# A new issue plan for a two-layer graph and expert network: other planned times, the same instructions

## The diff under test

Only numbers of the plan differ: the lags of the first layer, of the combine, of attention (unpaired and paired) and of the last norm, the places of GpSimd's reciprocal roots (`POW`, `PAIRED_POW`), and the starts and step lengths of the clocks. No instruction, size, buffer or semaphore is changed.

```diff
--- before.py
+++ after.py
@@ -292,12 +292,12 @@
 
 
 
-    lag = dict(load=-1.49, stats=0.04, meanvar=0.06, var_eps=0.49, neg_mean=1.35, xln=1.6, adj_turn=0.86, adjT=0.96,
-               agg=2.01, aggT=2.19, quad=2.83, prod=2.85, hid_ps0=2.39, ss=2.98, sumsq=3.03, x_b2=3.39, hid_ps1=3.35,
-               spread=3.05, rms=3.45, hid0=3.64, hid1=3.7, silu0=4.03, silu1=4.05, out=4.49, x=4.74, gate_stats=4.86,
-               gate_meanvar=4.88, gate_var_eps=4.98, gate_neg_mean=5.23, gate_xln=5.48, gate_turn=5.73, gate_xT=5.77,
-               gate_sum=6.01, logits=6.07)
-    POW = 0.37
+    lag = dict(load=-1.53, stats=0.04, meanvar=0.06, var_eps=0.33, neg_mean=1.19, xln=1.86, adj_turn=1.08, adjT=1.35,
+               agg=1.99, aggT=2.2, quad=2.8, prod=2.82, hid_ps0=2.48, ss=2.98, sumsq=3.0, x_b2=3.27, hid_ps1=3.36,
+               spread=3.02, rms=3.46, hid0=3.55, hid1=3.7, silu0=3.93, silu1=4.1, out=4.52, x=4.72, gate_stats=4.86,
+               gate_meanvar=4.88, gate_var_eps=5.02, gate_neg_mean=5.16, gate_xln=5.48, gate_turn=5.69, gate_xT=5.77,
+               gate_sum=6.01, logits=6.05)
+    POW = 0.42
     POW_OF = dict(x=1, rms=3, gate=5)
     DEPTH = 7
 
@@ -1104,7 +1104,7 @@
 
 
 
-    lag = dict(sum0=0.23, sum1=0.4, stats=0.81, meanvar=1.02, var_eps=1.1, powers=1.13, neg_mean=1.45, xln=1.73)
+    lag = dict(sum0=0.46, sum1=0.64, stats=0.89, meanvar=1.01, var_eps=1.03, powers=1.26, neg_mean=1.55, xln=1.81)
     RING = 4
 
     def __init__(self, sem, sb, c, xs, kept, route, experts, layer):
@@ -1234,18 +1234,18 @@
 
 
 
-    lag = dict(adj_load=-0.3, turn=0.37, xT=0.59, xp=0.87, xpT=0.89, A=1.01, squares=1.12, positive=1.34, leaky=1.49,
-               penalty=1.64, spread=2.14, score=2.16, masked=2.25, neg_max=2.33, exp=2.5, e_turn=2.66, inv_sum=2.69,
-               eT=2.93, out=3.51, h=3.53, h_exp=3.74, t=3.9, x=3.97, gate_stats=4.09, gate_meanvar=4.46,
-               gate_var_eps=4.48, gate_neg_mean=4.67, gate_xln=4.93, gate_turn=5.16, gate_xT=5.26, gate_sum=5.39,
-               logits=5.42)
-    paired_lag = dict(adj_load=-0.94, turn=0.53, xT=0.54, xp=0.63, xpT=0.64, A=0.83, squares=0.89, positive=0.98,
-                      leaky=1.11, penalty=1.23, spread=1.27, score=1.29, masked=1.39, neg_max=1.41, exp=1.54,
-                      e_turn=2.61, inv_sum=2.89, eT=2.79, out=3.14, h=3.16, h_exp=4.59, t=4.66, x=4.76,
-                      gate_stats=4.78, gate_meanvar=4.9, gate_var_eps=4.91, gate_neg_mean=5.13, gate_xln=5.36,
-                      gate_turn=5.55, gate_xT=5.58, gate_sum=5.87, logits=5.89)
-    POW = 0.54
-    PAIRED_POW = 0.04
+    lag = dict(adj_load=-0.64, turn=0.37, xT=0.69, xp=0.86, xpT=0.87, A=0.97, squares=1.12, positive=1.35,
+               leaky=1.51, penalty=1.93, spread=2.14, score=2.15, masked=2.23, neg_max=2.31, exp=2.48, e_turn=2.83,
+               inv_sum=2.75, eT=2.9, out=3.51, h=3.53, h_exp=3.73, t=3.89, x=3.99, gate_stats=4.36,
+               gate_meanvar=4.42, gate_var_eps=4.45, gate_neg_mean=4.64, gate_xln=4.77, gate_turn=5.23, gate_xT=5.26,
+               gate_sum=5.4, logits=5.42)
+    paired_lag = dict(adj_load=-0.81, turn=0.53, xT=0.54, xp=0.61, xpT=0.63, A=0.82, squares=0.93, positive=0.98,
+                      leaky=1.13, penalty=1.17, spread=1.26, score=1.28, masked=1.39, neg_max=1.43, exp=1.54,
+                      e_turn=2.6, inv_sum=2.76, eT=2.66, out=3.14, h=3.23, h_exp=4.62, t=4.68, x=4.73,
+                      gate_stats=4.84, gate_meanvar=4.97, gate_var_eps=4.99, gate_neg_mean=5.14, gate_xln=5.36,
+                      gate_turn=5.55, gate_xT=5.57, gate_sum=5.78, logits=5.89)
+    POW = 0.58
+    PAIRED_POW = 0.03
     PLACE = dict(mag=0, gate=2)
     DEPTH = 5.5
     NEG_SLOPE = -0.2
@@ -1566,8 +1566,8 @@
 
 
 
-    lag = dict(first=1.27, moe=1.48, stats=1.57, meanvar=1.88, var_eps=1.96, x_beta=0.37, powers=2.31, neg_mean=2.38,
-               normed=2.54, scaled=2.81, result=2.83, store=3.11)
+    lag = dict(first=1.18, moe=1.44, stats=1.65, meanvar=1.82, var_eps=1.98, x_beta=0.35, powers=2.37, neg_mean=2.39,
+               normed=2.58, scaled=2.79, result=2.83, store=3.17)
     RING = 4
 
     def __init__(self, sem, sb, c, w, xs, kept, route, experts, layer, out_dram, B):
@@ -1744,18 +1744,18 @@
 
 
 
-MLP = (-18.3, 7.99, 2.99)
-ROUTE = ((100.1, 2.39), (181.08, 1.99), (256.95, 0.71), (644.55, 1.53), (837.65, 1.1), (947.39, 2.71),
-         (1034.19, 0.92))
-SCATTER = ((164.67, 2.13), (248.42, 1.58), (311.55, 1.49), (684.15, 1.49), (864.05, 1.48), (1030.26, 1.02),
-           (1177.05, 2.1))
-TILES = ((251.35, 1.48), (391.32, 2.94), (548.43, 3.57), (787.24, 2.32), (960.82, 1.79), (1177.94, 1.62),
-         (1243.55, 1.65))
-GATHER = ((400.76, 7.7), (541.26, 10.79), (759.06, 8.86))
-COMBINE = ((415.76, 7.63), (555.23, 13.91), (778.73, 10.47))
-ATTENTION = ((434.54, 15.51, 13.97, 12.09), (621.61, 15.78, 16.32, 11.34), (811.21, 11.56, 13.4, 8.54))
+MLP = (-18.19, 8.0, 2.97)
+ROUTE = ((100.37, 2.41), (181.05, 1.99), (262.48, 0.74), (673.69, 1.47), (866.09, 1.09), (989.78, 2.61),
+         (1069.94, 0.87))
+SCATTER = ((168.74, 2.05), (253.48, 1.58), (351.38, 1.84), (716.61, 1.49), (893.62, 1.85), (1062.42, 1.25),
+           (1223.26, 1.88))
+TILES = ((250.94, 1.87), (419.96, 2.94), (577.4, 3.57), (815.12, 2.11), (991.67, 1.79), (1233.72, 1.62),
+         (1299.33, 1.66))
+GATHER = ((428.4, 8.25), (570.34, 10.19), (789.07, 10.18))
+COMBINE = ((443.97, 7.7), (583.75, 13.86), (811.86, 9.38))
+ATTENTION = ((463.51, 15.51, 13.97, 12.11), (650.66, 15.78, 16.32, 11.23), (839.15, 11.56, 13.4, 9.04))
 WEIGHTS = 262.0
-LAST = ((947.26, 8.07), (1208.74, 6.48), (1274.96, 6.67), (1314.98, 5.8))
+LAST = ((972.81, 8.9), (1263.58, 6.59), (1329.64, 5.77), (1403.41, 5.75))
 
 
 class Plan:
```

## The program it belongs to

```python
def reference(x, adj, ...):
    x = x + _L0_gnn_ref(_layernorm(x, axis=-1), adj, ...)
    x = x + _L0_ffn_ref(_layernorm(x, axis=-1), ...)   # top 2 of 8 experts, GELU, hidden 512
    x = x + _L1_gnn_ref(_layernorm(x, axis=-1), adj, ...)
    x = x + _L1_ffn_ref(_layernorm(x, axis=-1), ...)   # top 2 of 16 experts, ReLU, hidden 256, then a layer norm
    return x
...
def _L1_gnn_ref(x, adj, W_a, bias):
    Xp = jnp.einsum('bnf,fo->bno', x, W_a)
    A = jnp.einsum('bno,bmo->bnm', Xp, Xp)
    mag = jnp.linalg.norm(A, axis=2, keepdims=True)
    A = A / (mag * jnp.swapaxes(mag, 1, 2))
    e = jnp.where(A >= 0, A, NEG_SLOPE * A)
    att = jnp.where(adj > 0, e, MASK_VAL)
    att = jax.nn.softmax(att, axis=2)
    h = jnp.einsum('bnm,bmf->bnf', att, x) + bias
    return jax.nn.elu(h)
```

## Baseline

| | before |
|---|---|
| median of 3 runs | 1110.75 us (1108.59 to 1113.13) |
| the profiled execution's own time | 1108.59 us |
| its span in the profile | 1106.0 us |
| PE busy | 919.8 us (83%) |
| PEld busy | 828.6 us (75%) |
| DVE busy | 692.5 us (63%) |
| ACT busy | 684.6 us (62%) |
| POOL busy | 647.0 us (58%) |
| instructions in the profile | 28003 |

### Profiler output for the unedited kernel

One profiled execution on the slowest core, in us unless ns is written; L12 is line 12 of the kernel. 1 busy time (PEld: TensorE's weight loads), 2 busy tenths in 40 slices (PEclk: granted clock), 3 DMA queues, 4 the chain that ended last, 5 costly groups with the idle time before them and its releaser, 6 DMA issues.

```text
span 1106.0 us, 28003 instructions
## 1 busy us (share of the span) xinstructions
PE 919.8 (83%) x6619; PEld 828.6 (75%) x6619; DVE 692.5 (63%) x2848; ACT 684.6 (62%) x2093; POOL 647.0 (58%) x670
## 2 busy tenths in 40 slices
PE   6999999998997999878998887988867877877800
PEld 4999788888997999868888786877757766766600
DVE  4888888874321475456578456689678763266654
ACT  2555655556553577777877775777767764666621
POOL 2332248877777571044542766767866677766673
PEclk9999999999998999989999995999999998999955
DMA  6556244537886885344675633766435775878721
GB/s 185 203 206 223 77 123 132 131 98 224 243 246 184 238 250 160 112 136 135 177 202 150 179 122 89 201 178 180 150 111 157 218 231 175 237 202 230 218 76 51
DMA packets 216252, 189.11 MB, mean 171 GB/s; under 512 B 32289, under 2 KB 184865, under 8 KB 215969
## 3 DMA queue, kind: packets, MB, share of 16 engines
q1 hardware_dynamic: 199712, 153.75, 47.8%
q0 software_dynamic: 16384, 33.59, 10.4%
HBM read 130.82 MB, written 56.43 MB: 169 GB/s over the span
## 4 chain that ended last, share of the span: by engine, by line
PE 49%; issue 18%; POOL 14%; DVE 7%; ACT 6%; DMA 1%; SPq 1%; ACTq 1%; DVEq 1%; POOLq 0%
PE bank L1002 17%; PE bank L994 15%; POOL x_rows L1098 6%; PE bank L476 2%; PE bank L417 2%; POOL l_y L1627 2%; PE bank L984 2%; PE bank L1397 2%; POOL a_powers L397 2%; ACT e_hidT L1058 2%; PE bank L440 1%; POOL c_powers L1365 1%; PE bank L1423 1%; PE bank L231 1%; POOL m_y L1140 1%
## 5 line engine op out<-in xcount | busy, mean ns | idle before, releaser
L994 PE MATMUL bank<-e_xT,e_W 128*128 128x128 f32 x1944 | 282.9, 282 | 13.2 <-ACT e_xT L1042 3.2
L994 PEld LDWEIGHTS bank<-e_xT,e_W 128*128 128x128 f32 x1944 | 252.7, 196 | 19.9 <-issue 9.5
L1058 ACT ACTIVATE e_hidT<-bank,b_b 128x128 f32<-128x128 f32 x596 | 170.8, 373 | 108.5 <-PE bank L994 107.4
L1002 PE MATMUL bank<-b_W,e_hidT 128*128 x1192 | 168.6, 285 | 9.9 <-ACT e_hidT L1058 7.3
L1002 PEld LDWEIGHTS bank<-b_W,e_hidT 128*128 128x128 f32 x1192 | 147.4, 194 | 16.7 <-issue 13.0
L1058 ACT ACTIVATE e_hidT<-bank,d_b 128x128 f32<-128x128 f32 x376 | 118.1, 366 | 64.8 <-PE bank L994 62.5
L1098 POOL DMA_INDIRECT x_rows<-kept,d_slot x128 | 127.8, 998 | 48.1 <-issue 35.3
L1002 PE MATMUL bank<-d_W,e_hidT 128*128 x752 | 131.3, 298 | 27.7 <-issue 14.2
L1627 POOL DMA_INDIRECT l_y<-y_rows,d_slot x128 | 126.0, 984 | 37.3 <-issue 36.1
L1098 POOL DMA_INDIRECT x_rows<-kept,b_slot x128 | 124.5, 973 | 37.4 <-issue 37.0
L1079 DVE TENSOR_TENSOR e_y<-bank,b_b 128x128 f32<-128x128 f32 x149 | 43.3, 291 | 163.1 <-PE bank L1002 159.0
(11 more groups left out here) (175 smaller groups left out, 1852.9 us busy)
## 6 DMA issues: line engine op xcount, KB each, us to landing
e_W<-in_L_ffn_W SPq DMA_DIRECT2D x149, 256.0 KB
e_W<-in_L_ffn_w SPq DMA_DIRECT2D x188, 128.0 KB
e_x<-x_rows SPq DMA_DIRECT2D x165, 128.0 KB
y_rows<-e_y SPq DMA_DIRECT2D x165, 128.0 KB
x_rows<-kept SPq DMA_DIRECT2D x22, 512.0 KB, 4.5
a_adj<-in_adj SPq DMA_DIRECT2D x32, 256.0 KB, 2.9
c_adj<-in_adj SPq DMA_DIRECT2D x32, 256.0 KB
xs<-in_x SPq DMA_DIRECT2D x32, 128.0 KB
```

The source lines that it names most:

```text
L994: mm = pe.matmul(self.hidT_ps[n % 2][:, P * k:P * k + P], self.W1[:, w, P * k:P * k + P], self.xT[:, n % 2], start=True, stop=True)
L1002: mm = pe.matmul(self.tile_ps[n % 2][:, 256:256 + D], self.hidT[:, n % 2, P * k:P * k + P], layer.W2[:, k * D:][:, bass.ds(column, D)], st ...
L1058: op = act.activation(self.hidT[:, n % 2, P * k:P * k + P], self.hidT_ps[n % 2][:, P * k:P * k + P], ACT.Gelu if layer.gelu else ACT.Relu, ...
```

## Timing with the edit

Run time went up by 0.64%.

| | before | after |
|---|---|---|
| median of 20 runs | 1110.67 us (1103.94 to 1116.9) | 1118.21 us (1112.03 to 1125.6) |
| ratio to before | | 1.0064, 95% interval 1.0046 to 1.0083 |
| span of the profiled execution | 1106.0 us | 1118.5 us |
| PE busy | 919.8 us | 926.9 us |
| mean granted clock of TensorE | 0.946 | 0.932 |

The change makes the kernel slower by 0.64%, 7.5 us. The two profiled executions are 12.5 us apart, as single runs of one kernel differ by some microseconds; so the traces tell where time goes, and the medians how much.

A forecast was written before the change was run, and what follows sets the result against it. TensorE was taken to bound most of the kernel, so gains could come only from waits. The terms -5, -2, +3 and -1 summed to -5 us, giving 1106 us, with a range of 1091 to 1121 us.

The forecast's parts named there:

- where the limit lies: Whole kernel: same instructions reordered, so gains come only from waits; TensorE bounds most of it, and order matters where it idles.
- The waits on the exponential and on the projected copy: Attention: 5 us saved of TensorE's 16.7 us exponential wait (unpaired), 2 us of 14.0 us before product A (paired).
- the 3 us to be given back: Narrower unpaired gaps before A and between turn and copy, and expert waits on their activation copy landing elsewhere: 3 us lost.
- The first layer: First stage: TensorE busy for 207.75 of 215.00 us, so the new order can win at most a few microseconds.
- The tail: Tail on GpSimd: one reciprocal root of the chunk before the last moves ahead of the final gathers, 1 us at most.
- The way to the other side: All three segments: tighter gaps put new 0.3 us TensorE waits on some 40 expert tiles, 12 us, about 1118 us.

## Looking back

### Why the prediction was wrong

The forecast was 1106 us, a gain of 5 us out of TensorE's waits; measured were 1118.21 us against 1110.67 us, ratio 1.0064. The time lies inside the stated range of 1091 to 1121 us, but the kernel got slower and not faster.

**The main cause.** The new plan slows the gathers of the first expert layer's last chunk (8.86 to 10.18 a graph in plan time), so that on GpSimd the last of them fall in between the 40 scatters of the second expert layer's second chunk. That queue has no slack there: an indirect DMA takes 1.3 us of it, attention's reciprocal roots stand in the same queue, and in the old kernel none of its gaps from 757 to 812 us is longer than 0.32 us. With these two numbers alone put into the old kernel, it took 1120.81 us, ratio 1.0092 (1.0060 to 1.0125): seven gathers ahead of two of the roots made two attention steps last 35.6 us instead of 27.3 us, TensorE got 332 matmuls done instead of 380 between 757 and 825 us, its granted clock was 0.90 instead of 0.97, and the first expert tile of that chunk came 10.5 us later. In the whole change the gathers are the largest part that was found, and not all: with them alone put back, it still took 1115.55 us, ratio 1.0024 (1.0 to 1.0048).

**The step that failed first: where the limit lies.** The forecast went through TensorE's waits and the lags that touch them, and gave the planned starts and rates of the scatters, gathers and tiles no term at all. It never compared neighbours on GpSimd, although the row from which it took TensorE's idle time has GpSimd busy for 112.03 of 160.00 us, and each issue gap of 0.3 us comes on top. In the old plan the last gather is due at 863 (759.06 + 11.75 x 8.86) and the scatter begins at 864; in the new one the gathers last until 909 (789.07 + 11.75 x 10.18), and the scatter begins at 894. The diff shows it without any run.

**The waits on the exponential and on the projected copy.** Forecast were 5 us saved where TensorE waits for the exponential before it turns the attention weights, by new lags in the unpaired segment. That term was larger than what was there: of the 16.7 us of this wait over the run only 1.1 us lie in the unpaired segment, from 700 us on, and 15.6 us in the paired segments, where the turn keeps its place. The 1.1 us went, and the total came to 15.7 us. The 2 us forecast for the paired segments, where TensorE waits for the projected copy before the product A, came (3.8 to 1.3 us there; 14.0 to 12.2 us in all), and of the 3 us to be given back, the experts' wait for their copy gave back 1.8 us (12.1 to 13.9 us; all of this from one trace of each kernel). The unpaired part doesn't show in the time: with the unpaired lags alone put back the kernel took 1120.24 us, ratio 1.0067 (1.0036 to 1.0098), as with the new ones. The paired lags were not put back alone.

**The first layer.** Forecast: at most a few microseconds, since TensorE is busy for 207.75 of 215.00 us, and nothing in the sum. With the first layer's new order alone the old kernel took 1103.67 us, ratio 0.9933, 7.9 us less. The same 215 us window holds more matmuls in the same busy time (1412 before, 1448 in the changed kernel). A busy share near 100% was read as a limit. The Trainium skill, "Perfetto Trace Analysis", section "Identifying the Most-Contended Engine", says that matmul busy share doesn't tell how close one is to the roofline; the trace agrees, 134 against 142 matmuls in 20 us that are both full.

**The tail.** Forecast: 1 us at most, from a reciprocal root that moves ahead of the final gathers. The root moved, from behind 111 to behind 104 of the last norm's 128 gathers, but from the start of the last tile's transpose to the end of the span both kernels take 55.6 us, so nothing came.

**The way to the other side** was named as new waits of expert tiles, 12 us, 1118 us. That the time is that of the forecast's own counter-case is luck, as the mechanism isn't its: it is one queue and one place, not 40 small waits.

**The sum, as far as it is shown.** The first layer gives -0.67 points. The early clocks behind it (routes and scatters of the first expert layer and its first chunk's tiles), with the old order later on, bring the ratio from 0.9933 to 0.9978; the late gathers bring it to 1.0068, and the whole change has 1.0064. The parts of the change don't add up in every order: with the gathers alone taken out of the whole change the ratio was 1.0024, and not 0.9978 as in the kernel that has the old rates later on. So the later clocks and lags seem to have a cost of their own of nearly half a per cent, which doesn't show while the gathers hold attention up. What of them costs it isn't settled. The scatter of the second expert layer's second chunk, planned at 1.85 instead of 1.48 a step, is a candidate, argued and not tested: with the gathers put back its last instruction starts at 820.4 us, against 810.7 us with the old rate, and in the changed kernel attention's roots lose 6.6 us on the old kernel's between 805 and 834 us of its time, behind the stretch of the late gathers. What in the early clocks costs 0.45 points isn't settled either; in the traces 1.4 us of it are there by the first attention graph, and 3.3 us more appear near 485 us, where the granted clock was 0.63 from 480 to 490 us instead of 0.96, which may be that one execution.

### What to carry to other kernels

In a kernel whose order comes from planned times, read a change of the plan queue by queue: for each engine, list which streams overlap before and after, and begin with queues that mix long instructions without dependencies (indirect DMAs) with short ones that a chain waits for. Here a rate that grows by 15% moved the end of one stream past the start of the next one, although their starts kept their distance. Before a share of a wait is taken as saved, look up in which stretch the wait lies and whether the change touches that stretch. And take matmuls per microsecond, of the same mix, and not busy share, to judge whether TensorE has room.

### What the runs showed of the hardware

An indirect DMA of 128 rows holds GpSimd for 0.96 to 1.0 us and 0.3 us of issue, about the same for scatter and gather, and a reciprocal root of 128x4 takes 1.04 us on the same queue. The granted clock differed between orders of the same instructions: in the 68 us from 757 us TensorE was busy for 53.58 us at 0.97 before, 51.42 us at 0.91 in the changed kernel, and 50.59 us at 0.90 with the late gathers alone. Less busy time didn't always go with a lower clock: with the gathers alone put back it was 50.46 us at 0.97. For the same 6619 matmuls PE's busy time rose from 919.8 to 926.9 us, while the mean granted clock fell from 0.946 to 0.932. So of the 12.5 us between the two profiled executions 7.1 us are busy time and only 5.4 us idle time of TensorE, in a change that touches no instruction.
